# The last layer's normalised blocks 2 and 3 turned by VectorE squares and on-chip DMAs instead of TensorE

**Profiler page.** How to read it: one execution, slowest core, us unless ns; L and a number is a source line. 1 busy time by engine, 2 the same in 40 slices (tenths; PEclk the granted TensorE clock), 3 DMA queues, 4 the chain that set the end, 5 groups by cost and what they waited for, 6 DMA issues and landing times.

```text
span 256.9 us, 4630 instructions
## 1 busy us (share of the span) xinstructions
PE 237.8 (93%) x1702; PEld 150.9 (59%) x1707; DVE 181.8 (71%) x342; ACT 159.2 (62%) x263; POOL 75.2 (29%) x115
## 2 busy tenths in 40 slices
PE   5899999878987979989999999999999999999994
PEld 2586776634433456453564375267468778878883
DVE  0779899889997888989699998986932612324035
ACT  1256545597216978977986797798673666352420
POOL 4434788561003023200903900920540100000000
PEclk9999999999999999999999999999999999999999
DMA  6999692000000000000000000000000000200204
GB/s 209 351 384 220 170 281 98 0 3 0 4 0 0 0 0 3 0 3 0 4 0 0 3 0 4 0 3 0 0 3 1 0 0 0 84 0 4 81 0 163
DMA packets 11872, 13.32 MB, mean 52 GB/s; under 512 B 2788, under 2 KB 10852, under 8 KB 11620
## 3 DMA queue, kind: packets, MB, share of 16 engines
q1 hardware_dynamic: 11852, 13.05, 16.8%
HBM read 10.95 MB, written 2.10 MB: 51 GB/s over the span
## 4 chain that ended last, share of the span: by engine, by line
PE 54%; DVE 18%; issue 3%; POOL 2%; ACT 2%; DVEq 0%; POOLq 0%
PE ps L890 18%; DVE big L1630 6%; PE ps L975 5%; DVE big L1706 5%; PE ps L765 4%; PE ps L798 4%; PE ps L829 4%; PE ps L742 4%; PE ps L720 4%; PE ps L810 2%; DVE st L319 1%; DVE x_sb L1678 1%; PE ps L780 1%; PE ps L352 1%; PE ps L818 1%
## 5 line engine op out<-in xcount | busy, mean ns | idle before, releaser
L1706 DVE SCALAR_TENSOR_TENSOR big<-big,mask 128x1024 f32<-128x1024 f32 x40 | 49.6, 1299 | 0.0
L1200 ACT ACTIVATE big<-ps,shift_c 128x1024 f32<-128x1024 f32 x40 | 42.8, 1113 | 6.2 <-PE ps L765 5.2
L1184 ACT ACTIVATE big<-ps,b1e 128x512 fp8e4<-128x512 f32 x32 | 21.9, 686 | 27.9 <-PE ps L890 27.9
L1428 POOL TENSOR_TENSOR x_sb<-x_sb,borow 128x256 f32<-128x256 f32 x16 | 19.5, 1251 | 36.4 <-DVE big L1706 36.4
L890 PE MATMUL ps<-big_r,w1eh 128*128 128x512 f32 x96 | 26.6, 399 | 0.2 <-issue 0.2
L1820 DVE TENSOR_TENSOR big<-ps,big 128x256 f16<-128x256 f32 x16 | 6.8, 424 | 21.1 <-PE ps L975 20.3
L765 PE MATMUL ps<-r,kz 32*128 32x512 f32 x128 | 21.1, 640 | 0.0
L1630 DVE TENSOR_SCALAR_CACHE_REDUCE big<-ps,b1i 128x1024 f32<-128x1024 f32 (+1 forms) x17 | 19.6, 1221 | 0.5 <-PE ps L670 0.5
L890 PEld LDWEIGHTS ps<-big_r,w1eh 128*128 128x128 f32 x96 | 17.5, 188 | 4.2 <-issue 0.6
L332 POOL TENSOR_TENSOR nmean<-st,minus 128x4 f32<-128x4 f32 x12 | 3.4, 285 | 50.2 <-DVE st L319 50.2
L670 PE MATMUL ps<-r 128*128 128x512 bf16 x62 | 15.8, 381 | 2.5 <-DVE big L1630 2.0
(11 more groups left out here) (191 smaller groups left out, 464.4 us busy)
## 6 DMA issues: line engine op xcount, KB each, us to landing
x_sb<-x SPq DMA_DIRECT2D x4, 512.0 KB, 6.6
big<-w SPq DMA_DIRECT2D x2, 1024.0 KB, 9.8
out<-r SPq DMA_DIRECT2D x3, 512.0 KB, 2.9
big<-maskT SPq DMA_DIRECT2D x1, 1024.0 KB, 11.8
big<-w_1T SPq DMA_DIRECT2D x1, 1024.0 KB, 6.5
w1e_sb<-w_1T SPq DMA_DIRECT2D x1, 1024.0 KB, 7.8
big<-maskT SPq DMA_DIRECT2D x4, 208.0 KB
wq_sb<-wq1T SPq DMA_DIRECT2D x1, 512.0 KB
```

The lines of the kernel that those rows point to most:

```text
L1184: nc.scalar.activation(h8[:, blk % 2, m, :], ps[:, relu_bank(m, blk), :], ACT.Relu, bias=b1e[:, m:m + 1], saturate=False).then_inc(f_h8, 1)
L1200: nc.scalar.activation(es[:, u], ps[:, 2 * (u % 2):2 * (u % 2) + 2, :], ACT.Exp, scale=HD ** -0.5, bias=shift_c[:]).then_inc(t_exp, 1)
L1428: nc.gpsimd.tensor_tensor(x_sb[:, t, :], x_sb[:, t, :], borow[:], ALU.add).then_inc(x_bo, 1)
L1706: nc.vector.scalar_tensor_tensor(out=es[:, u], in0=es[:, u], scalar=CAP, in1=mask[:, 1 if u < 2 else 0, TB * blk:TB * (blk + 1)].unsqueeze ...
```

**Timings so far.**

| what | value |
|---|---|
| time, median of 3 runs (lowest to highest) | 260.15 us (259.51 to 260.44) |
| profiled execution: its own time, and its span in the trace | 258.92 us, 256.9 us |
| TensorE matmul busy | 237.8 us (93%) |
| VectorE, ScalarE, GpSimd busy | 181.8 us (71%), 159.2 us (62%), 75.2 us (29%) |
| TensorE's granted clock over the span | 0.999 of full speed |
| bytes moved by DMA | 13.32 MB, hardly any between 45 us and the first store of a result |

**Reference program.**

```python
x = x + L0_xattn(layernorm(x), ctx)            # softmax(Q K^T) V, one head
x = x + L0_ffn(layernorm(x))                   # 8-bit integer quantised, relu between
x = x + L1_xattn(layernorm(x), ctx, ctx, mask) # 16 heads of 16, masked
x = x + L1_ffn(layernorm(x))

def L1_ffn(x, w1, b1, w2, b2):
    h = relu(x @ w1.T + b1)                    # 256 -> 1024
    out = fp8(h) @ fp8(w2).T + fp16(b2)        # e4m3 and 5-10 bit roundings
    return fp16(out)
```

**Patch.** Blocks 2 and 3 are no longer turned by TensorE. VectorE turns each normalised tile in squares of 32 x 32 (`square_turns`), 16 DMAs of the SyncE queue move the squares of a block to the partitions they belong to (32 KB each), ScalarE makes the rounded part from SBUF (`moved_hi`) and VectorE the rest (`moved_lo`), two instructions each for a block. On ScalarE the normalisation of block 3 moves up to follow the second relu of block 1; `moved_hi(2)` follows the sixth relu of block 1, and `moved_hi(3)` the first of block 2. On VectorE both blocks' squares and `moved_lo(2)` stand ahead of `result(0)`, and `moved_lo(3)` ahead of `result(1)`.

```diff
--- before.py
+++ after.py
@@ -121,6 +121,8 @@
         attnT = big[:, 15360:16384].rearrange("p (c t) -> p c t", c=DC)
         y16 = big[:, 8192:8704].bitcast(F16).rearrange("p (j d) -> p j d", j=TPB)
         b2e16 = big[:, 8704:8832].bitcast(F16)
+        squares = [big[:, at:at + 1024].rearrange("p (q k j c) -> p q k (j c)", q=4, k=DC, j=TPB) for at in (8832, 11264)]
+        moved_T = [big[:, at:at + 1024].rearrange("p (k a n) -> p k a n", k=DC, a=4) for at in (10240, 12288)]
         xn3T = big_r[:].rearrange("p (r c t) -> p r c t", r=2, c=DC)
 
         w1eh = rounded_view("w1eh", [P, DC, F])
@@ -206,7 +208,8 @@
         d_x = [sem(f"d_x{blk}") for blk in range(NBLK)]
         passed = sem("passed")
         raw_zero, pool_const, dve_const = sem("raw_zero"), sem("pool_const"), sem("dve_const")
-        w_unit = sem("w_unit")
+        w_unit, t3_sq = sem("w_unit"), sem("t3_sq")
+        moved = [sem(f"moved{i}") for i in range(2)]
         warm_ok, g_cent = sem("warm_ok"), sem("g_cent")
         p_k, p_v, p_g, p_ke, p_ve, p_ge = (sem("p_" + n) for n in ("k", "v", "g", "ke", "ve", "ge"))
         w_abs, w_bias, w_s, w_sc, w_rn, w_q, w_T, w_ev = (
@@ -299,6 +302,14 @@
             return sum((m in DVE_INT[b]) == by_dve for b in range(blk + 1) for m in range(FC)
                        if b < blk or m < FC // 2 * (half + 1))
 
+        def moved_in(blk, k):
+
+            return moved_T[blk - 2][:, k].rearrange("p a (j c) -> p a j c", j=TPB)
+
+        def xn3_of(blk, r, k):
+
+            return xn3T[:, r, k, TB * blk:TB * (blk + 1)].rearrange("p (j a c) -> p a j c", j=TPB, a=4)
+
         def hidden_bank(u):
 
             return (1, 3, 6)[u % 2 if u < 6 else (u + 2) % 3]
@@ -338,7 +349,8 @@
 
         def norm_apply(act, ln, src, t, j):
 
-            act.wait_ge(ln.T, done(ln.T, t + 1 - TPB))
+            if not (ln is LN[3] and t >= 3 * TPB):
+                act.wait_ge(ln.T, done(ln.T, t + 1 - TPB))
             nc.scalar.activation(stage[:, j, :], src[:, bass.ds(t, 1), :], ACT.Identity, bias=nmr[:, bass.ds(t, 1)],
                                  scale=rstd[:, bass.ds(t, 1)]).then_inc(ln.xn, 1)
 
@@ -408,6 +420,12 @@
             sp.dma_start(b1e[:], b1_1).then_inc(d_f1, 16)
             sp.dma_start(b2erow[:], row(b2_1)).then_inc(d_f1, 16)
             out_v = out.rearrange("(t p) d -> p t d", p=P)
+            for i in range(2):
+                sp.wait_ge(t3_sq, TPB * (i + 1))
+                for a in range(4):
+                    for q in range(4):
+                        sp.dma_start(moved_T[i][32 * q:32 * (q + 1), :, a, :], squares[i][32 * a:32 * (a + 1), q, :, :]
+                                     ).then_inc(moved[i], 16)
             with sp.Fori(0, NBLK - 1) as blk:
                 sp.wait_ge(f_y, done(f_y, TPB * blk + TPB))
                 sp.dma_start(out_v[:, tiles(blk, 0, TPB), :], x3[:, tiles(blk, 0, TPB), :]).then_inc(stored, 16)
@@ -962,9 +980,7 @@
             def turn3(j, blk):
                 if blk == 1 and j < 2:
                     pe.wait_ge(f_h8, done(f_h8, 5 + j))
-                if blk == 2 and j == 0:
-                    pe.wait_ge(f_h8, done(f_h8, FC))
-                norm_turn(pe, LN[3], TPB * blk + j, j, 2 if blk == 1 else 0)
+                norm_turn(pe, LN[3], TPB * blk + j, j, 2)
 
             def output(blk):
                 pe.wait_ge(f_h8, done(f_h8, FC * blk + FC))
@@ -998,9 +1014,8 @@
             turn3(3, 1)
             hidden(7, 0)
             for blk in range(1, NBLK - 1):
-                for step, n in ((hidden, 0), (hidden, 1), (hidden, 2), (hidden, 3), (turn3, 0), (turn3, 1), (hidden, 4),
-                                (turn3, 2), (turn3, 3), (hidden, 5), (hidden, 6), (hidden, 7)):
-                    step(n, blk + 1 if step is turn3 else blk)
+                for m in range(FC):
+                    hidden(m, blk)
                 output(blk - 1)
             for m in range(FC):
                 hidden(m, NBLK - 1)
@@ -1296,11 +1311,13 @@
             def apply3(blk):
                 act.wait_ge(LN[3].nmr, blk + 1)
                 for j in range(TPB):
+                    if blk == 3:
+                        act.wait_ge(t3_sq, j + 1)
                     norm_apply(act, LN[3], x3, TPB * blk + j, j)
 
             def xn3_hi(j, blk):
                 act.wait_ge(LN[3].T, done(LN[3].T, TPB * blk + j + 1))
-                nc.scalar.copy(xn3T[:, 0, :, bass.ds(P * (TPB * blk + j), P)], turned(j, 2 if blk == 1 else 0)).then_inc(LN[3].xnT, 1)
+                nc.scalar.copy(xn3T[:, 0, :, bass.ds(P * (TPB * blk + j), P)], turned(j, 2)).then_inc(LN[3].xnT, 1)
 
             last = NBLK - 1
             relu(2, 0)
@@ -1317,11 +1334,23 @@
             xn3_hi(2, 1)
             xn3_hi(3, 1)
             relu(7, 0)
-            for blk in range(1, NBLK - 1):
-                apply3(blk + 1)
-                for step, n in ((relu, 0), (relu, 1), (relu, 2), (relu, 3), (xn3_hi, 0), (xn3_hi, 1), (relu, 4),
-                                (xn3_hi, 2), (xn3_hi, 3), (relu, 5), (relu, 6), (relu, 7)):
-                    step(n, blk + 1 if step is xn3_hi else blk)
+
+            def moved_hi(blk):
+                act.wait_ge(moved[blk - 2], 256)
+                for k in range(DC):
+                    nc.scalar.copy(xn3_of(blk, 0, k), moved_in(blk, k)).then_inc(LN[3].xnT, 2)
+
+            apply3(2)
+            for m in range(FC):
+                relu(m, 1)
+                if m == 1:
+                    apply3(3)
+                if m == 5:
+                    moved_hi(2)
+            relu(0, 2)
+            moved_hi(3)
+            for m in range(1, FC):
+                relu(m, 2)
             for m in range(FC):
                 relu(m, NBLK - 1)
 
@@ -1835,11 +1864,29 @@
             dve.wait_ge(t_pv, done(t_pv, 2 * NBLK))
             nc.vector.tensor_copy(b2e16, b2erow[:]).then_inc(e_b2, 1)
             dve.wait_ge(e_b2, 1)
-            with dve.Fori(1, NBLK - 1) as blk:
+
+            def square_turns(blk):
                 for j in range(TPB):
-                    xn3_lo(j, blk + 1)
-                result(blk - 1)
-            result(NBLK - 2)
+                    dve.wait_ge(LN[3].xn, TPB * blk + j + 1)
+                    nc.vector.transpose(
+                        squares[blk - 2].rearrange("p q k (j c) -> p j k q c", j=TPB)[:, j],
+                        stage[:, j, :].rearrange("p (k q c) -> p k q c", k=DC, q=4)).then_inc(t3_sq, 1)
+
+            def moved_lo(blk):
+                for k in range(DC):
+                    dve.wait_ge(LN[3].xnT, done(LN[3].xnT, TPB * blk + 2 * k + 2))
+                    nc.vector.tensor_tensor(xn3_of(blk, 1, k), moved_in(blk, k), xn3_of(blk, 0, k).bitcast(F32), ALU.subtract
+                                            ).then_inc(LN[3].xnTl, 2)
+
+            dve.wait_ge(t_OT, done(t_OT, 2 * NBLK))
+            dve.wait_ge(t_aT, done(t_aT, 2 * NBLK))
+            square_turns(2)
+            square_turns(3)
+            moved_lo(2)
+            result(0)
+            moved_lo(3)
+            result(1)
+            result(2)
             result(NBLK - 1)
```

**After the run.** Run time went up by 1.9%.

The kernel became slower: 263.92 us median (263.14 to 266.8, 4 runs) against 259.84 us (259.51 to 260.44) before on the same chip, a ratio of 1.0188 with a 95% interval of 1.0151 to 1.0225. The forecast was 259.0 us.

A forecast was written before the change was run, and what follows sets the result against it. TensorE's own work was taken to bound the kernel from 203 us to the end. From 260.15 us, 2.4 us of turns were subtracted and 1.3 us of waiting added, giving 259.0 us, range 257.9 to 261.2.

The forecast's parts named there:

- What TensorE saves: Tile turns of blocks 2 and 3 leave TensorE, all on the path: about 2.4 us less.
- The square turns and the two passes from SBUF: Block 2 on VectorE and ScalarE: last square turn about 0.4 us, ending near 206.5; rounded and remaining part about 2 us.
- The place of the wait: TensorE waits at block 0's third output tile, due at 216.5, for the first result, coming at about 217.8.
- The issue of the DMAs: One queue issues block 2's 16 DMAs at 0.41 to 0.5 us each, the last at 212.8 to 214.1.
- the forecast wait of 1.3 us: TensorE waits about 1.3 us in block 0's output, mostly eating block 2's saving.
- The landing: Block 2's last DMA lands 1.8 us after it is issued, near 215.3.
- What a long wait does to the clock: TensorE's wait in block 0's output entered the sum as 1.3 us; no slow-clock term was given.
- Block 3 "moved a whole block ahead of need": Block 3's squares are moved a whole block before they are needed, so its 1.2 us saving stays.
- The way to a slower kernel that the prediction named: Square turns cost twice as much, issues half a microsecond; block 2's hidden chunks start 2.5 us later: 261.4 us.
- The order on VectorE: Block 2's remaining part stands ahead of block 0's results on VectorE, so the first result comes at about 217.8.

**Why the prediction was wrong.**

The prediction said 259.0 us, a gain of about 1 us; the kernel took 263.92 us against 259.84. The main cause is that one queue issues the 16 DMAs of block 2 one after the other, most of them 0.64 us apart (0.63 with half the bytes): TensorE waits 4.58 us for a result of block 0 that VectorE makes behind the late block, and then runs at half clock, which costs 2.35 us more, and that outweighs the 2.43 us of turns that it no longer does. With eight of block 2's DMAs left out and ScalarE waiting for the other eight alone, the kernel took 257.51 us against 259.89 before it.

- **What TensorE saves: right.** About 2.4 us of turns on the path were forecast, and the traces give 2.43.
- **The square turns and the two passes from SBUF: right.** The squares were to end 3.1 us after the first hidden chunk of block 1 starts, and they ended 3.13 us after it. The passes were priced at about 2 us together and took 2.05 (219.56 to 221.61). The place of the wait, ahead of the third output tile of block 0, was right too.
- **The issue of the DMAs: this step failed.** It took 0.41 to 0.5 us an issue, from four loads early in the kernel that took 0.41 each, though four other loads on the same queue in that trace took 0.56 each. The on-chip DMAs started 0.64 us apart, the first three gaps 0.70 to 0.97, so from the first issue to the last it took 10.11 us instead of some 6.9. That alone made the block 3.2 us later than forecast, and the forecast wait of 1.3 us became 4.58. The landing was sized rightly: 1.8 us forecast and 1.86 measured, both from the start of the last issue. Halving the bytes in each DMA left an issue at 0.59 us and the kernel at 263.55 us. The Trainium skill, in "DMA: Bandwidth & Descriptors" under "Rules for kernel authors", advises to join many small transfers, since under 64 KB one pays mostly overhead; the runs agree, 0.60 us for 32 KB and 0.59 for 16 KB.
- **What a long wait does to the clock: missing from the sum.** It priced a wait as its length alone. After the 4.58 us of idle time the granted clock was 0.50 of full speed, 1.2 GHz, and two output tiles took 3.57 us instead of 1.75. With twenty spare matmuls laid into the wait, the same tiles took 1.91 us and the kernel 262.71 us. The Trainium skill, in "TensorE: Matmul & The Clock Gate" under "Part 1: The HAM clock gate", says that the array's clock goes to half when the engine has been idle; this trace agrees with 0.50 after 4.58 us of idle time, while with block 0's results put ahead of block 2's rest an idle time of 2.48 us left the clock at 1.00.
- **Block 3 "moved a whole block ahead of need": wrong, though the change's own trace hides it.** The need was read from TensorE, but the first to wait for the block is ScalarE, where the rounding stands behind the first relu of block 2. With block 2 given back to TensorE and block 3 alone by squares, ScalarE stood 5.57 us at that place, TensorE 2.63 us behind it, and the kernel took 262.77 us against 259.89. With that rounding moved behind the sixth relu it took 258.12 against 260.16, and the stretch from the first hidden chunk of block 1 to the last output matmul took 48.80 us against 50.10, near the 1.21 us that the turns of one block are worth.
- **The way to a slower kernel that the prediction named** needed square turns at twice the price and issues of half a microsecond. The turns kept their price, 0.38 us each for block 2; it was the issues alone, and they went past that bound.
- **The order on VectorE** was not the cause by itself, though it made the wait for block 2 dearer: with block 0's results put ahead of block 2's rest the kernel still took 262.68 us. TensorE then waited 2.48 us for block 2, without a slow clock behind it, and 2.67 us for block 3's place on ScalarE.

Not tried: the full change with ScalarE's rounding of both blocks moved behind the relus, or the DMAs dealt out to two queues. What these would give is open, and so is why an on-chip DMA takes longer to issue than the loads that the forecast went by.

**What to carry to other kernels.**

Price a transfer that replaces work on a busy engine by its number of issues times the gap on its queue, plus one landing, counted from the start of the last issue; here sixteen took 10.11 us from the first issue to the last, with the DMA engines a quarter busy. Take the gap from DMAs of like form; where a trace has none, the rows of other forms give only a rough range: the loads' 0.41 us was not the gap of these. Ask for every engine in the chain where its instruction stands in program order: a wait for data that only the next block needs still holds back all that is behind it. And price a long wait of TensorE with the slow clock after it, not by its length alone.

**What the runs showed of the hardware.**

- DMAs from SBUF to SBUF on one queue were issued 0.64 us apart for the most part (0.60 and 0.04 between), and 0.63 with 16 KB instead of 32; they landed 1.8 to 1.9 us after the start of their issue as a rule, in the change at most 2.6. Of the loads in the kernel before, the first seven took 0.43 to 0.51 us of issue, four later ones 0.41 apiece, another four 0.56, and single ones up to 4.69. What makes the difference was not tried.
- An idle time of 4.58 us on TensorE in the change, and of 4.43 us with half the bytes in each DMA, was followed by a granted clock of 0.50, and the matmuls behind it ran at half speed at first; idle times of 2.48 and 2.67 us in one kernel and 2.63 in another left the clock at 1.00.
- VectorE turned a tile of 128 x 256 in squares of 32 in 0.38 us (1.52 us for four in a row), no more than adding the bias to such a tile took (0.42).
